# Tap weights of a deformable convolution in 32x32 TensorE tiles over two column tiles and two banks, and its horizontal weight made by ScalarE with Relu

## The chip, the cores and the metric

One Trainium2 chip, eight cores. Each core runs the same program on its own data (one image, half of the output channels); there is no exchange between cores. The metric is the time on the device, in microseconds (us), of the slowest of the eight cores.

## The reference

Input x is 4 x 128 x 128 x 128 (images, channels, rows, columns). A first layer works on the last 32 x 32 patch of each image (four rounds of a small attention, each with a statistical test that can stop them). The second layer is where the change lies:

```python
xd = relu(group_norm(conv1x1(x, w1)))            # 32 channels
offset = conv3x3(xd, w_off)                      # 18 planes: (dy, dx) for each of 9 taps
# for each tap k and pixel: py = y + ky + dy, px = x + kx + dx, bilinear sample of xd there (0 outside)
sampled = corner(y0, x0) + corner(y0, x0 + 1) + corner(y0 + 1, x0) + corner(y0 + 1, x0 + 1)
out1 = einsum('bckhw,ock->bohw', sampled, w_def) # 32 x 32 weights for each tap
out = relu(group_norm(conv1x1(out1 + xd, w3))) + x
```

## The kernel before

Everything is float32 but for the two operands of the offset selection (bfloat16). Phase 1 reads x from HBM in 16 steps (line 278), makes the 32 channels of xd before their norm and the first layer's patch. On the GpSimd queue it also loads the constants of phase 2, `fixed`, `sel`, `w36` and `wbd` (line 322), and waits for all four before it casts two of them. Phase 3 does not run in practice. Phase 2, `phase2`, is the stage of the change.

**Tiling.** The image is worked off in 8 chunks of 16 rows (`CHUNKS`). The 128 partitions are four strips of 32: as channels, strip q holds the columns from 28q on; the last 16 columns are cut by rows instead, four rows for each strip. So a chunk is 512 columns of 128 partitions: 448 (`MAIN`) and 64. Offsets are small, so a sample needs only three neighbouring rows (a = 0, 1, 2) and the columns near it.

**A slot** s is one tap of one chunk (9 in a chunk, 72 in all):
- TensorE, `offsets(s)` (line 1039): two matmuls select the tap's distances; `ps_d` (horizontal, line 1043) waits until ScalarE has read `ps_d` of slot s-1 (`away_ready`), `ps_y` (vertical, line 1045) until it has read `ps_y` of slot s-1 (`y_ready`). Both are one bank each, with no second buffer.
- ScalarE, `distance(s)` (line 956): away = |ps_d|. Then `fall(s)` (lines 961, 962): ydown = ps_y and ady = |ps_y|, which waits until the planes of slot s-2 are made.
- VectorE, `triangle(s)` (line 1117): hat = min(away, 1) - 1, the negative of the horizontal weight. GpSimd, `positive(s)` (line 901): hatp = -hat.
- VectorE, `weigh(s, a)` for a = 2, 1, 0 (lines 1133, 1127, 1125): three planes of weights; the last one waits for hatp and ends the slot (`planes_ready`).

**A set** u is three slots, the three kx of one ky. It is sampled in two steps n = 2u and 2u+1 (48 steps):
- TensorE, `sample(n)` (line 1081): 32 x 32 matmuls, four row tiles one after the other, of two column blocks of `BLOCKS` in turn (`PAIRS`: blocks 0 and 1 of 6 and 5 rows in the even step, blocks 2 and 3, 5 rows and the edge, in the odd one). `TURN` shifts the column tile of every second block by one, so that the two blocks of a step use different tiles and banks. Of one tile that makes 1,512 and 1,260 columns in the even step, 1,260 and 576 in the odd one, each column in two passes. It waits for the planes of the whole set.
- ScalarE, `keep(n)` (line 968): copies the sampled values from `ps_v` to `vs`.
- TensorE, `add_taps(n)` (line 1055): for each of the step's two blocks and each kx a full 128 x 128 matmul against a block-diagonal weight `wbd`, six in a step, of 168, 140, 140 and 64 columns by block, summed into one bank `ps_sum`. It stands in step n+2.

**Side work**, in a bank of its own, `ps_side`: `fill(use)` on TensorE and `drain(use)` on ScalarE. For each chunk a 3x3 convolution (`conv`, lines 1027, 1032) that makes the offsets of a later chunk, and two final 1x1 matmuls (`h`, line 1036), after `add_up` (lines 1149, 1151) has added xd to the sum. `drain` of an h is six ScalarE instructions (lines 947, 949), of the conv one (line 940). The offsets are then cut in three bfloat16 parts by GpSimd (`cut`) and put in place by 8 DMAs (`place_cuts`, line 849).

**Order.** Each engine's order is written out. TensorE in step n: the first of `taps_at(n)`'s slots (`offsets`), then `add_taps(n - 2)`, then the fills of `uses(n)`, then the second slot's `offsets` if there is one, then `sample(n)`. `taps_at` gives two slots (3u+4, 3u+5) for an even step and one (3u+6) for an odd one:

```python
for n in range(STEPS):
    for s in taps_at(n)[:1]:
        offsets(s)
    if n >= 2:
        add_taps(n - 2)
    for use in uses(n):
        fill(use)
    for s in taps_at(n)[1:]:
        offsets(s)
    sample(n)
```

ScalarE in step n: `distance`, `fall` of the first slot, `keep(n - 1)`, the drains of `uses(n)`, `distance`, `fall` of the second. `uses(n)` puts the conv at `CONV_STEP` (even steps, one in each chunk) and the two h at `H_STEP` and one step later. Before step 0 four slots are made ahead (`AHEAD`). After the last step come `add_taps` of the last two steps and the last chunk's two h.

Of the kernel before, what the change touches and what calls it, by code (L numbers as in the profile page):

```python
# [16 lines left out]
F32 = mybir.dt.float32  # L17
# [17 lines left out]
K = 3  # L35
# [35 lines left out]
TURN = (0, 1, 0, 1)  # L71
# [3 lines left out]
CONV_STEP = lambda t: max(0, 2 * K * (t - 1) - 2)  # L75
H_STEP = 2 * K + 2
# [3 lines left out]
ADD_AT = TAPS + 5  # L80
STORES = 2 * (CHUNKS + 1)
# [51 lines left out]
def phase1(nc, a, patch, xdp, xst, gn, h_all, first, last):  # L133
# [6 lines left out]
    with ExitStack() as ctx:  # L140
# [64 lines left out]
        wbd, sel2, w36, pxd, pyd, shifted, xw = first  # L205
# [60 lines left out]
        with nc.Block() as block:  # L266
# [29 lines left out]
            def _(pool):  # L296
# [24 lines left out]
                for dst, src in ((fixed, a["fixed"]), (sel32, a["sel"]), (w36[:, :, :], a["w36"]), (wbd[:, :, :, :], a["wbd"])):  # L321
                    pool.dma_start(dst, src).then_inc(first_loaded, 16)
# [410 lines left out]
def phase2(nc, patch, xdp, xst, gn, h_all, hstat, flag, xres, xres_ready, xown, out, out_stored, first, last):  # L733
# [6 lines left out]
    with ExitStack() as ctx:  # L740
        sb = lambda n, s, d=F32: ctx.enter_context(nc.sbuf_tensor(n, s, d))
        sem = lambda n: ctx.enter_context(nc.semaphore(n))
        wbd, sel2, w36, pxd, pyd, shifted, xw = first
# [8 lines left out]
        hatp = sb("hatp", [C, 2, BANK])  # L752
        planes = sb("planes", [C, PLANE_SETS, K, K, BANK])
        xT = sb("xT2", [C, 2, XW])
        vs = sb("vs", [C, K * BANK])
# [12 lines left out]
        (shifted_made, shifted_done, first_made, first_cleared, turned, shifted_loaded, xd_step, xd_made, xd_stored,  # L768
         side_filled, side_drained, cut_step, px_loaded, d_filled, y_filled, away_ready, y_ready, hat_ready, hatp_ready,
# [3 lines left out]
            "side_filled side_drained cut_step px_loaded d_filled y_filled away_ready y_ready2 hat_ready2 hatp_ready "  # L773
# [11 lines left out]
        V_AT = np.cumsum([0] + [K * width for width in WIDTHS]).tolist()  # L785
        SUM_AT = np.cumsum([0] + WIDTHS).tolist()

        def uses(n):

            found = [(("conv", 0), t) for t in range(1, CHUNKS) if n == CONV_STEP(t)]  # L790
            for b in range(2):
                if (n - H_STEP - b) % (2 * K) == 0 and n >= H_STEP + b:
                    found += [(("h", b), (n - H_STEP - b) // (2 * K))]
            return found

        FIRST_USES = [(("conv", 0), 0)]
        LAST_USES = [use for n in range(STEPS, STEPS + 2 * K) for use in uses(n) if use[0][0] == "h" and use[1] <= LAST]
# [20 lines left out]
        with nc.Block() as block:  # L818
# [65 lines left out]
            def _(pool):  # L884
# [11 lines left out]
                def positive(s):  # L896
# [4 lines left out]
                    in_turn(nc.gpsimd.tensor_scalar(hatp[:, s % 2, :], hat[:, s % 2, :], -1.0, 1.0, ALU.mult, ALU.mult), hatp_ready, s + 1)  # L901
# [16 lines left out]
                for s in range(SLOTS):  # L918
                    t, k = divmod(s, TAPS)
                    positive(s)  # L920
# [11 lines left out]
            def _(act):  # L932
                def drain(use):
# [7 lines left out]
                    else:  # L941
                        for m in range(2):
                            q, half = 2 * n + m, slice(OWN * m, OWN * m + OWN)
                            source = ps_side[half, 0:MAIN].rearrange("p (r x) -> p r x", x=STRIDE)
                            for ph in range(2):
# [4 lines left out]
                                                        ps_side[half, MAIN:].rearrange("p (r x) -> p r x", x=EDGE), ACT.Copy)  # L950
# [13 lines left out]
                def keep(n):  # L964
                    act.wait_ge(v_filled, n + 1)
                    at_least(act, taps_added, n - 1)
                    for g in PAIRS[n % 2]:
                        done = nc.scalar.activation(vs[:, V_AT[g]:V_AT[g + 1]], ps_v[:, g, 0:K * WIDTHS[g]], ACT.Copy)  # L968
# [19 lines left out]
                for s in range(AHEAD):  # L988
                    distance(s)
                    fall(s)  # L990
                for n in range(STEPS):
                    for m, s in enumerate(taps_at(n)):
# [3 lines left out]
                        fall(s)  # L996
                    if n:
# [3 lines left out]
                    for s in taps_at(n)[1:]:  # L1001
                        distance(s)
                        fall(s)
                keep(STEPS - 1)
# [10 lines left out]
            def _(pe):  # L1015
                def fill(use):
# [22 lines left out]
                def offsets(s):  # L1039
# [559 lines left out]
```

## Time and profile before

| what | us |
|---|---|
| median of the runs (3) | 487.77 (487.43 to 490.18) |
| the profiled execution, its own time | 486.6 |
| its span, core 7, the slowest | 485.0 |
| spans of the eight cores | 476.9 to 485.0 |
| mean granted TensorE clock of the cores | 0.888 to 0.908 |

The span runs from the first to the last instruction of a core; the rest of the execution's own time lies around it. Engines: PE is TensorE (PEld its weight loads), ACT ScalarE, DVE VectorE, POOL GpSimd, SPq the sync engine's queue. In the timeline a row is one instruction or several of one kind (xN), with its start, its length, and in brackets the idle time before it and what ended that. Matmuls overlap, so the time from one start to the next says what one costs. Each float32 matmul is two records, one for each pass. Phase 2 runs from 157 to 475 us in core 7, with its steady part from 204 to 449 us.

### The profile page before, as it was taken

To read this page: it belongs to the slowest core of one execution; us is meant where nothing else is said; L and a number is where in the kernel's file an instruction comes from. 1 tells how busy PE (TensorE), PEld (TensorE's weight loads), DVE (VectorE), ACT (ScalarE), POOL (GpSimd) and SP (SyncE) were. 2 spreads that over 40 slices of the span, in tenths; PEclk is the share of its full clock that TensorE was granted. 3 is DMA by queue.
4 is the path that set the end of the run, shared out by engine and by line. 5 is a ranking of instruction groups with operands and counts; after the bars stand their busy time and mean duration, and the time that the engine had idled before them with its cause. 6 is when DMAs were issued, how large, how long until landed. Compare 5 with 4: busy or idle time off the path is not lost.

```text
span 485.0 us, 18600 instructions; the slowest of 8 cores (476.9 to 485.0 us)
## 1 busy us (share of the span) xinstructions
PE 383.6 (79%) x8232; PEld 248.7 (51%) x8232; DVE 318.6 (66%) x588; ACT 229.4 (47%) x506; POOL 120.8 (25%) x128
## 2 busy tenths in 40 slices
PE   0766969796836438799999999999999999999300
PEld 0222534343212104578678677687787777878100
DVE  0224647573474737979679787797797887961281
ACT  1301304130202244656756866767658568672281
POOL 5000000501200014435244262272452532420000
PEclk9997979898585556999999999999999999999655
DMA  8997999999500680281802604406218021000056
GB/s 216 310 325 254 297 303 289 334 297 320 174 1 0 134 171 11 62 167 24 165 5 51 135 3 97 90 13 122 55 23 164 3 66 26 5 3 5 0 148 201
DMA packets 60917, 61.48 MB, mean 127 GB/s; under 512 B 34032, under 2 KB 49456, under 8 KB 60320
## 3 DMA queue, kind: packets, MB, share of 16 engines
q1 hardware_dynamic: 59792, 56.97, 44.7%
q0 software_dynamic: 464, 2.79, 1.7%
q8 instruction: 66, 1.08, 0.9%
q10 hardware_dynamic: 576, 0.48, 0.4%
q14 instruction: 19, 0.16, 0.1%
HBM read 51.33 MB, written 6.46 MB: 119 GB/s over the span
## 4 chain that ended last, share of the span: by engine, by line
PE 48%; ACT 5%; DVE 4%; issue 3%; SPq 2%; POOL 1%; DMA 1%; POOLq 0%; DVEq 0%; ACTq 0%
PE ps_v L1081 20%; PE ps_sum L1055 14%; PE ps_side L1027 4%; PE ps_d L1043 3%; PE ps_side L1036 3%; PE ps_y L1045 3%; DVE h_all L1217 2%; SPq L849 2%; ACT h_all L947 2%; ACT away L956 1%; ACT ady L962 1%; ACT ydown L961 1%; PE ps_side L1032 1%; DMA pxd<-cuts 0%; DMA pyd<-cuts 0%
## 5 line engine op out<-in xcount | busy, mean ns | idle before, releaser
L1081 PE MATMUL ps_v<-planes,xT 32*32 32x252 f32 (+5 forms) x5376 | 122.6, 301 | 0.5 <-issue 0.5
L901 POOL TENSOR_SCALAR hatp<-hat 128x512 f32<-128x512 f32 x72 | 67.8, 942 | 193.9 <-DVE hat L1117 187.4
L1081 PEld LDWEIGHTS ps_v<-planes,xT 32*32 32x32 f32 x5376 | 96.8, 104 | 33.2 <-issue 14.3
L1055 PEld LDWEIGHTS ps_sum<-vs,wbd 128*128 128x128 f32 x576 | 77.7, 190 | 7.7 <-issue 1.1
L1055 PE MATMUL ps_sum<-vs,wbd 128*128 128x140 f32 (+2 forms) x576 | 78.0, 285 | 1.5 <-issue 1.0
L956 ACT ACTIVATE away<-ps_d 128x512 f32<-128x512 f32 x72 | 43.5, 604 | 66.6 <-PE ps_d L1043 66.5
L1117 DVE TENSOR_SCALAR hat<-away 128x512 f32<-128x512 f32 x72 | 41.4, 575 | 46.7 <-ACT away L956 46.7
L1133 DVE SCALAR_TENSOR_TENSOR planes<-ydown,hat 128x512 f32<-128x512 f32 x72 | 65.6, 911 | 0.8 <-ACT ady L962 0.6
L1127 DVE SCALAR_TENSOR_TENSOR planes<-ady,hat 128x512 f32<-128x512 f32 x72 | 55.2, 767 | 0.0
L1125 DVE SCALAR_TENSOR_TENSOR planes<-ydown,hatp 128x512 f32<-128x512 f32 x72 | 49.4, 687 | 0.5 <-POOL hatp L901 0.5
L968 ACT ACTIVATE vs<-ps_v 128x504 f32<-128x504 f32 (+1 forms) x96 | 42.8, 515 | 7.1 <-PE ps_v L1081 7.1
L407 PE MATMUL ps_y<-xr,w_in 128*32 128x480 f32 x256 | 42.4, 691 | 3.9 <-issue 2.5
L961 ACT ACTIVATE ydown<-ps_y 128x512 f32<-128x512 f32 x72 | 43.0, 598 | 5.1 <-DVE planes L1125 4.5
L962 ACT ACTIVATE ady<-ps_y 128x512 f32<-128x512 f32 x72 | 43.6, 606 | 0.0
L1043 PE MATMUL ps_d<-pxd,sel 128*128 128x512 bf16 x72 | 28.9, 401 | 12.4 <-DMA pxd<-cuts 10.7
L531 DVE BATCH_NORM_STATS2 y2stat<-ps_y 128x6 f32<-128x480 f32 x32 | 21.1, 659 | 20.2 <-PE ps_y L407 19.9
L1045 PE MATMUL ps_y<-pyd,sel 128*128 128x512 bf16 x72 | 28.5, 396 | 4.5 <-ACT ady L962 3.6
L947 ACT ACTIVATE h_all<-ps_side 64x224 f32<-64x224 f32 x64 | 22.5, 351 | 14.0 <-PE ps_side L1036 13.4
L1027 PE MATMUL ps_side<-shifted,w 96*32 96x448 f32 x192 | 26.4, 646 | 3.1 <-ACT shifted L976 3.1
L426 PE MATMUL ps_k<-patch,proj 128*32 128x512 f32 x32 | 16.7, 650 | 14.8 <-DMA others<-in_patches 14.8
L319 POOL COPY shifted<-xres 32x2286 f32<-32x2286 f32 (+1 forms) x3 | 6.3, 2086 | 82.0 <-ACT xres L342 81.9
L342 ACT ACTIVATE xres<-ps_y 128x256 f32<-128x256 f32 x16 | 6.2, 385 | 42.8 <-PE ps_y L416 42.8
(216 smaller groups left out, 438.2 us busy)
## 6 DMA issues: line engine op xcount, KB each, us to landing
xr<-in_x SPq DMA_DIRECT2D x16, 1920.0 KB, 14.1
shifted<-xd_padded SPq DMA_DIRECT2D x21, 320.0 KB, 5.3
xres<-in_xown SPq DMA_DIRECT2D x16, 256.0 KB, 4.2
out<-h_all SPq DMA_DIRECT2D x14, 256.0 KB, 3.9
xw<-xd_padded SPq DMA_DIRECT2D x28, 80.0 KB, 3.5
xd_padded<-xres SPq DMA_DIRECT2D x4, 520.0 KB, 7.3
others<-in_patches SPq DMA_DIRECT2D x1, 1536.0 KB, 13.1
h_all<-in_sel POOLq DMA_DIRECT2D x1, 1152.0 KB, 7.7
```

Of the source, the lines that this page charges most:

```text
L901: in_turn(nc.gpsimd.tensor_scalar(hatp[:, s % 2, :], hat[:, s % 2, :], -1.0, 1.0, ALU.mult, ALU.mult), hatp_ready, s + 1)
L956: nc.scalar.activation(away[:, s % 2, :], ps_d[:, :], ACT.Abs).then_inc(away_ready, 1)
L961: nc.scalar.activation(ydown[:, s % 2, :], ps_y[:, :], ACT.Copy)
L962: nc.scalar.activation(ady[:, s % 2, :], ps_y[:, :], ACT.Abs).then_inc(y_ready, 1)
L1027: mm = nc.tensor.matmul(bank[WINDOW * q:WINDOW * q + WINDOW, 0:MAIN], w36[:, ky, :], shifted[:, HALO - 1 + ky:HALO - 1 + ky + ROWS, STRIDE ...
L1043: nc.tensor.matmul(ps_d[:, :], sel2[:, 0, k, :], pxd[:, t % 2, :], start=True, stop=True).then_inc(d_filled, 1)
L1045: nc.tensor.matmul(ps_y[:, :], sel2[:, 1, k, :], pyd[:, t % 2, :], start=True, stop=True).then_inc(y_filled, 1)
L1055: mm = nc.tensor.matmul(ps_sum[:, SUM_AT[g]:SUM_AT[g + 1]], wbd[:, TURN[g], K * ky + kx, :], vs[:, V_AT[g] + kx * WIDTHS[g]:V_AT[g] + (kx ...
L1081: mm = nc.tensor.matmul(out[IC * quad:IC * quad + IC], xT[part, t % 2, at + r * WINDOW:at + (r + 1) * WINDOW], moving, start=(r == i0 + ky ...
L1125: nc.vector.scalar_tensor_tensor(target, ydown[:, s % 2, :], 0.0, hatp[:, s % 2, :], ALU.max, ALU.mult).then_inc(planes_ready, 1)
L1127: nc.vector.scalar_tensor_tensor(target, ady[:, s % 2, :], -1.0, hat[:, s % 2, :], ALU.add, ALU.mult)
L1133: nc.vector.scalar_tensor_tensor(target, ydown[:, s % 2, :], 0.0, hat[:, s % 2, :], ALU.min, ALU.mult)
```

## The change

It has six parts.

1. `wbd` (four 32 x 32 blocks on a diagonal, two turns) becomes `wtap`, 32 columns wide; the load on the GpSimd queue goes from 2 x 9 x 128 to 9 x 32 columns.
2. `add_taps` takes a whole set: for each kx and each of the four row tiles two 32 x 32 matmuls, one of 232 columns (blocks 3 and 0) straight, one of 280 columns (blocks 1 and 2) to the tile one column further, each class with a bank of its own: 24 matmuls instead of 12. It is issued in odd steps only, from step 3 on, three steps after the set's first; the last set after the loop. `keep` writes `vs` in another column order.
3. The bank that `ps_side` had is given to the second class; side work shares the bank of `ps_y`. So a fill also waits for `fall` of the last slot issued, and `ps_y` waits for the last drain.
4. `triangle` moves from DVE to ACT, behind `fall`: hat = Relu(1 - away), now positive. POOL makes hatn = -hat (`negative`). DVE weighs a = 0 (with hat), then 1 and 2 (with hatn), and `planes_ready` comes with the last.
5. `add_up` reads the edge and two classes, three instructions instead of two; `count` moves from the first to the sixth slot of a chunk.
6. The conv goes three steps earlier and the h to steps 9 and 11 (and every sixth) instead of 8 and 9, so all of them fall in odd steps.

```diff
-TURN = (0, 1, 0, 1)
+TURN = (0, 1, 1, 0)
+COLUMNS_AT = (64, 232, 372, 0)
+CLASSES = ((0, 232, 0), (232, BANK, 1))
-CONV_STEP = lambda t: max(0, 2 * K * (t - 1) - 2)
-H_STEP = 2 * K + 2
+CONV_STEP = lambda t: max(0, 2 * K * (t - 1) - 5)
+H_STEP = 2 * K + 3
...
-        ps_sum = ctx.enter_context(nc.psum_tensor("ps_sum", [C, BANK], F32))
+        ps_sum = ctx.enter_context(nc.psum_tensor("ps_sum", [C, len(CLASSES), BANK], F32))
-        ps_side = ctx.enter_context(nc.psum_tensor("ps_side", [C, BANK], F32))
+        ps_side = ps_y
...
+                def triangle(s):
+                    act.wait_ge(away_ready, s + 1)
+                    at_least(act, hatn_ready, s - 1)
+                    at_least(act, planes_ready, s - 1)
+                    nc.scalar.activation(hat[:, s % 2, :], away[:, s % 2, :], ACT.Relu, bias=1.0, scale=-1.0).then_inc(hat_ready, 1)
...
                 def keep(n):
                     act.wait_ge(v_filled, n + 1)
-                    at_least(act, taps_added, n - 1)
+                    at_least(act, taps_added, n // 2)
...
                 def fill(use):
                     (kind, n), t = use
                     at_least(pe, side_drained, NUMBER[use] - 1)
+                    at_least(pe, y_ready, placed["y"])
+                    placed["side"] = NUMBER[use]
...
                     at_least(pe, y_ready, s)
+                    at_least(pe, side_drained, placed["side"])
+                    placed["y"] = s + 1
                     nc.tensor.matmul(ps_y[:, :], sel2[:, 1, k, :], pyd[:, t % 2, :], start=True, stop=True).then_inc(y_filled, 1)
...
-                def add_taps(n):
-                    u, pair = divmod(n, 2)
+                def add_taps(u):
                     t, ky = divmod(u, K)
-                    pe.wait_ge(v_kept, n + 1)
+                    pe.wait_ge(v_kept, 2 * u + 2)
...
+                    for kx in range(K):
+                        for r in range(4):
+                            for c, (lo, hi, turn) in enumerate(CLASSES):
+                                part, quad = slice(IC * r, IC * r + IC), (r - turn) % 4
+                                mm = nc.tensor.matmul(ps_sum[IC * quad:IC * quad + IC, c, lo:hi], wtap[part, K * ky + kx, :], vs[part, kx, lo:hi],
+                                                      start=(ky == 0 and kx == 0), stop=False, skip_group_check=True)
...
-                    if n >= 2:
-                        add_taps(n - 2)
+                    if n % 2 and n >= 3:
+                        add_taps((n - 3) // 2)
...
-                add_taps(STEPS - 2)
-                add_taps(STEPS - 1)
+                add_taps(SETS - 1)
```

## Rows read from the trace of the kernel before

**Rows 1.** Of the page, the costliest groups; columns as said there: busy us, mean ns | idle before.

```profile
L1081 PE MATMUL ps_v<-planes,xT 32*32 32x252 f32 (+5 forms) x5376 | 122.6, 301 | 0.5 <-issue 0.5
L901 POOL TENSOR_SCALAR hatp<-hat 128x512 f32<-128x512 f32 x72 | 67.8, 942 | 193.9 <-DVE hat L1117 187.4
```

**Rows 2.** Busy time by engine of two stretches; then granted clock, DMA share, GB/s.

```profile
48.00:72.00 24.00, 19.88 (x400) 10.10 (x392) 13.02 (x35) 5.88 (x12) 0.00 (x0) 0.89 1.00 303
303.67:336.70 33.03, 32.88 (x814) 24.61 (x815) 27.86 (x44) 22.66 (x53) 13.40 (x14) 1.00 0.36 73
```

**Rows 3.** The chain that ended last, in order of time, one chunk: start, us, what.

```profile
303.67 0.39 PE ps_y L1045
...
305.39 0.91 PE ps_side L1036 x2
...
309.11 1.57 PE ps_sum L1055 x12
...
336.70 0.39 PE ps_y L1045
```

**Rows 4.** Timeline of phase 2, a stretch of one chunk.

```profile
306.24 2.34 PE L1081 MATMUL ps_v<-planes,xT 32*32 32x84 f32 x104
...
310.61 0.96 PE L1027 MATMUL ps_side<-shifted,w 96*32 96x448 f32 x8
...
313.34 0.39 PE L1043 MATMUL ps_d<-pxd,sel 128*128 128x512 bf16 x1
...
318.44 2.34 PE L1081 MATMUL ps_v<-planes,xT 32*32 32x84 f32 x104
...
320.71 0.39 PE L1043 MATMUL ps_d<-pxd,sel 128*128 128x512 bf16 x1
...
320.93 0.38 PE L1045 MATMUL ps_y<-pyd,sel 128*128 128x512 bf16 x1
...
321.13 0.60 ACT L956 ACTIVATE away<-ps_d 128x512 f32<-128x512 f32 x1 [1.66 <-PE ps_d L1043]
...
321.63 0.59 ACT L961 ACTIVATE ydown<-ps_y 128x512 f32<-128x512 f32 x1
...
322.10 0.61 ACT L962 ACTIVATE ady<-ps_y 128x512 f32<-128x512 f32 x1
...
322.94 0.38 PE L1045 MATMUL ps_y<-pyd,sel 128*128 128x512 bf16 x1
...
323.25 2.76 PE L1081 MATMUL ps_v<-planes,xT 32*32 32x84 f32 x120
...
325.94 0.39 PE L1043 MATMUL ps_d<-pxd,sel 128*128 128x512 bf16 x1
```

**Rows 5.** ACT in the timeline, an h drained; then of its groups the Relu from SBUF.

```profile
300.12 0.71 ACT L947 ACTIVATE h_all<-ps_side 64x224 f32<-64x224 f32 x2 [0.43 <-PE ps_side L1036]
...
302.04 0.60 ACT L956 ACTIVATE away<-ps_d 128x512 f32<-128x512 f32 x1
...
L1012 ACT ACTIVATE h_all<-h_all,t 128x512 f32<-128x512 f32 x16 | 11.4, 801 | 1.8 <-DVE t L130 1.8
```

**Rows 6.** Timeline of the start of phase 2, first chunk.

```profile
184.32 1.72 PE L1027 MATMUL ps_side<-shifted,w 96*32 96x448 f32 x8
...
185.20 0.60 ACT L961 ACTIVATE ydown<-ps_y 128x512 f32<-128x512 f32 x1 [0.98 <-DVE planes L1125]
...
204.10 0.39 PE L1043 MATMUL ps_d<-pxd,sel 128*128 128x512 bf16 x1 [1.33 <-DMA pyd<-cuts]
```

**Rows 7.** PE in the timeline of phase 1, near its end; then the DMA issues.

```profile
125.25 0.64 PE L416 MATMUL ps_y<-xr,w_in 128*32 128x256 f32 x3 [2.07 <-issue]
...
wbd<-in_wbd POOLq DMA_DIRECT2D x1, 1152.0 KB, 11.3
```

**Rows 8.** The chain, the last two sets.

```profile
430.53 2.69 PE ps_v L1081 x112
...
446.19 3.11 PE ps_sum L1055 x24
```

More of the change, by code:

```diff
@@ L80 @@
 ADD_AT = TAPS + 5
+COUNT_AT = 5
 STORES = 2 * (CHUNKS + 1)
@@ L204, in phase1 @@
         wts = sb("wts", [B * IC, B * PATCH])
-        wbd, sel2, w36, pxd, pyd, shifted, xw = first
+        wtap, sel2, w36, pxd, pyd, shifted, xw = first
         sizes = np.cumsum([0, 2 * TAPS * C, BANK, PADROWS * PW, PPIX, PPIX, PPIX]).tolist()
@@ L742, in phase2 @@
         sem = lambda n: ctx.enter_context(nc.semaphore(n))
-        wbd, sel2, w36, pxd, pyd, shifted, xw = first
+        wtap, sel2, w36, pxd, pyd, shifted, xw = first
         w3, same, g3, b3, last_loaded = last
@@ L990, in _ @@
                     fall(s)
+                    triangle(s)
                 for n in range(STEPS):
@@ L996, in _ @@
                         fall(s)
+                        triangle(s)
                     if n:
@@ L1003, in _ @@
                         fall(s)
+                        triangle(s)
                 keep(STEPS - 1)
@@ L1015, in _ @@
             def _(pe):
+                placed = {"y": 0, "side": 0}
                 def fill(use):
@@ L1123, in weigh @@
                     if a == 0:
-                        dve.wait_ge(hatp_ready, s + 1)
-                        nc.vector.scalar_tensor_tensor(target, ydown[:, s % 2, :], 0.0, hatp[:, s % 2, :], ALU.max, ALU.mult).then_inc(planes_ready, 1)
-                    elif a == 1:
-                        nc.vector.scalar_tensor_tensor(target, ady[:, s % 2, :], -1.0, hat[:, s % 2, :], ALU.add, ALU.mult)
-                    else:
                         dve.wait_ge(hat_ready, s + 1)
@@ L1132, in weigh @@
                         at_least(dve, v_filled, 2 * (u - PLANE_SETS + 1))
[L1133 removed]
+                        nc.vector.scalar_tensor_tensor(target, ydown[:, s % 2, :], 0.0, hat[:, s % 2, :], ALU.max, ALU.mult)
+                    elif a == 1:
+                        dve.wait_ge(hatn_ready, s + 1)
+                        nc.vector.scalar_tensor_tensor(target, ady[:, s % 2, :], -1.0, hatn[:, s % 2, :], ALU.add, ALU.mult)
+                    else:
+                        nc.vector.scalar_tensor_tensor(target, ydown[:, s % 2, :], 0.0, hatn[:, s % 2, :], ALU.min, ALU.mult).then_inc(planes_ready, 1)
                 def turn(t):
@@ L1176, in _ @@
                 reach(0)
-                triangle(0)
                 for s in range(SLOTS):
                     t, k = divmod(s, TAPS)
-                    weigh(s, 2)
-                    weigh(s, 1)
-                    if s + 1 < SLOTS:
-                        triangle(s + 1)
-                    weigh(s, 0)
+                    for a in range(K):
+                        weigh(s, a)
                     for n in range(1, CHUNKS):
@@ L1554, in layout @@
     w36[..., 0:2 * TAPS] = woff.transpose(4, 2, 3, 1, 0).reshape(K, IC, K, 2 * TAPS)
-    wbd = np.zeros((4, IC, 2, TAPS, 4, IC), np.float32)
-    for q in range(4):
-        for n in range(2):
-            wbd[(q + n) % 4, :, n, :, q] = i["L1_conv_w_def"].reshape(IC, IC, TAPS).transpose(1, 2, 0)
+    wtap = np.tile(i["L1_conv_w_def"].reshape(IC, IC, TAPS).transpose(1, 2, 0), (4, 1, 1))
     quarters = np.arange(PIX).reshape(QUARTERS, QROWS // STEP_ROWS, STEP_ROWS, W)
```

65 lines of the change are left out of this document (29 added, 36 removed).

## The prediction

> **What bounds the kernel now.** I read the table of stretches first. One chunk takes 33.03 us, 303.67 to 336.70, and in it TensorE is busy 32.88, VectorE 27.86, ScalarE 22.66, GpSimd 13.40, at the full clock of 2.4 GHz [rows 2]. Then the chain of waits over the same chunk: it runs nearly all through TensorE, and it begins and ends with a `ps_y` matmul, 33.03 us apart [rows 3]. So a microsecond taken off TensorE counts only if nothing else is late in its place. The timeline shows what would be. From one first `ps_d` of an even step (320.71) its own work goes on with `ps_y` at +0.22, the taps, the second slot's `ps_d` and `ps_y` (322.94) and the sample (323.25), and the next step begins at 325.94 [rows 4]. Beside it ScalarE reads the first slot: away at +0.42, ydown at +0.92, ady at +1.39, done at +2.00 [rows 4]. The second `ps_y` may not start before that, since the bank has no double. It started at +2.23. The taps (1.57 us [rows 3]) cover a stall that is there without them.
>
> **The taps, cost.** The cost of a pass in 32x32 tiles follows from the two samples: from first start to the next step 2.69 us where the fullest tile has 1,512 columns (323.25 to 325.94), 2.27 where it has 1,260 (318.44 to 320.71), each in two passes [rows 4]. The difference, 0.42 us for 504 columns, is 0.83 ns for a column of a pass, and 0.17 us are left for start and end. The new taps of a set have 280 columns, 3 kx and 2 passes in the fullest tile: 1,680 x 0.83 ns + 0.17 = 1.57 us. They cost what one of the two old blocks of a set costs (1.57 [rows 3]); the other is what TensorE is spared.
>
> The Trainium skill speaks against this tiling: in "TensorEngine Tiling (Array Packing)", Restrictions and Gotchas, different row tiles cannot access the same PSUM bank simultaneously. The samples already have four row tiles that write one bank in different quarters, and their matmuls of 301 ns on average take 122.6 us for 5,376 [rows 1], some 13 in flight. The trace is against a serial order here, and the new taps have the same form.
>
> **Even step.** The taps leave it. The order is `ps_d`, `ps_y`, stall, `ps_y` of the second slot at +2.00 +0.05 for the handover, sample 0.31 later, sample 2.69: 5.05 us against 5.23 (320.71 to 325.94 [rows 4]). The gain is 0.18, and not 1.57, as ScalarE's three reads are on the path.
>
> **Odd step.** `ps_y` at +0.22, sample tiles 0.31 later (as 322.94 to 323.25), taps 1.57: over at 2.10. All odd steps of a middle chunk now hold a fill, and a fill must wait for ady, at +2.05 by the same three reads: no more than the taps. Then h, 0.92 (305.39 to about 306.31 [rows 3]) plus 0.1 to go back to small tiles, and the sample 2.27: 5.39, twice. The conv took 2.73 (310.61 to 313.34 [rows 4]); with 0.05 for the change of tiles 2.10 + 2.73 + 0.05 + 2.27 = 7.15.
>
> **A chunk**: 3 x 5.05 + 2 x 5.39 + 7.15 = 33.08 us, against 33.03. For some six chunks +0.3 us. Bounds: -0.4 a chunk if tile changes cost nothing and taps overlap the fill's wait; +1.6 if every shared-bank wait adds 0.2 to 0.3.
>
> **The other engines in that chunk.** ScalarE gets nine triangles. The nearest row is a Relu from SBUF of the same size, 16 in 11.4 us with 801 ns for one: 0.71 from start to start, while the three reads from PSUM lie 0.47 to 0.50 apart [rows 5, 4]. I take 0.71, bounds 0.47 and 0.80. In an h set: even step 0.42 + 1.47 + 0.71 + keep 0.7 + 2.18 for the second slot = 5.5; odd step from 5.5, 2.18 + keep 0.9 + drain 1.92 (300.12 to 302.04 [rows 5]) = 10.5. It is wanted again at 5.05 + 5.39 + 0.42 = 10.86. It just fits. VectorE loses nine of four instructions in a slot and has room. But its second plane now waits for GpSimd's negative, 0.94 us [rows 1], behind hat: about 2.4 us from hat to the end of the slot. The slot of an even step's first place has hat at 2.7 us and is done at 5.1; `fall` of the odd step wants it at 6.0. That hides it; where GpSimd's cuts or the turn stand ahead, 0.3 us are left.
>
> **Start of phase 2.** The conv of chunk 1 starts at 184.32, before ScalarE reads slot 4: ydown at 185.20, after waiting 0.98 for planes [rows 6]. With the shared bank the conv must wait for that slot's ady, done 0.47 + 0.61 after ydown: 186.3. All that follows the conv (x36, cuts, eight DMAs) is a chain, and at 204.10 TensorE sits idle for its landing, 1.33 us [rows 6]. So the delay is paid: +2.0 us; bounds 1.2 and 2.6, by whether VectorE's shorter slot or GpSimd's wait inside it is worth more there.
>
> **Phase 1.** The load of `wbd`, 1,152 KB [rows 7], becomes 144. At the 303 GB/s of the stretch with full DMA [rows 2] that is 3.4 us less traffic at its end. TensorE has 2.07 us of idle there whose end the profile gives as issue [rows 7]; whether that hangs on the traffic isn't shown. I take -0.7, bounds 0 and -3.4.
>
> **Tail.** The last two sets have no offsets to wait for. From 430.53 to the end of the taps, 446.19 + 3.11, are 18.77 us [rows 8], and the h ahead of it 0.92. After: 2.69; taps, h, sample 1.57 + 1.02 + 2.27; 2.69; the same 4.86; keep 0.85; taps and their latency 1.82: 17.8. -1.9, and +0.1 for `add_up`'s third instruction: -1.8. Bounds -2.6 and -1.0.
>
> **Sum**: +2.0 - 0.7 + 0.3 - 1.8 = -0.2 us. The profiled execution took 486.6 (span 485.0 and 1.6 around it): 486.4. The median of the runs is 1.2 above it, so I forecast 487.6.
>
> **Rivals.**
> 1. *Faster.* The instruction-side idle and the rest of the DMA stretch were due to `wbd`'s load (-3.4), the conv of chunk 1 is hardly later (+1.2), sharing the bank costs nothing (-0.4 x 6) and the tail gives -2.6: -7.2, about 480.5. For it: the load is the last big one of the stretch. Against it: the chunk's four terms hang on ScalarE's reads, which have their rows.
> 2. *Slower, ScalarE becomes the bound of an h set.* Place: `distance` after the drain. It decides from about 0.85 us a triangle, where the slack of 0.36 is used up. At 1.0 us (SBUF contention with VectorE and GpSimd) a set's ScalarE work is 0.9 longer and 0.5 of that is late, in 14 sets with h, and in the conv's set the second slot slips too: +7; with a startup of 2.6 +9.5, about 497. For it: ScalarE goes from 22.66 to 29 busy us in 33 [rows 2]. Against it: the SBUF Relu of rows 5 ran beside VectorE.
> 3. *Slower, the clock.* TensorE now idles 1.3 us of each even step. In a stretch with 83% busy the granted clock was 0.89 [rows 2]; idle in that stretch came in longer pieces. At 0.93 in the 245 us of phase 2, with two thirds of the path in TensorE, it costs 12 us: about 499.
> 4. *The tap matmuls of different row tiles run one after another.* 24 x 2 passes x 256 columns x 0.83 ns = 10.2 us for a set in place of 1.57: +207 us, about 695. It is the tiling rule named above; the samples of rows 1 and 4 contradict it.
>
> **How the numbers follow.** Forecast (no change, 483 to 492) 0.55; rival 1 0.20; rival 2 0.17; rival 3 0.07; rival 4 0.01. A measurement of this kernel can tell about 1%, 4.9 us. Faster by over 1%: 0.20; within: 0.56; slower: 0.24. The range of 8 in 10 goes from 480 (rival 1) to 498 (rival 2 and a part of 3).
>
> **What would show it right or wrong.** Right: in an even step the second `ps_y` starts just after ady of the first slot, and TensorE's idle before it is charged to ady, 1.2 us or more, 24 times; the taps of a set take 1.5 to 1.7 us; a chunk stays within 32.6 to 34; `ps_d` of chunk 1 comes near 206 at the same end of phase 1; Relu lies 0.7 before its follower. Wrong: a chunk of 31 or less, with VectorE or ScalarE slack I did not see; rows of ACT without idle time in h sets (rival 2); a granted clock under 1.00 between 240 and 440 us (rival 3); the end of phase 1 more than 2 us earlier (rival 1).

## The result, and the profile after

| what | us |
|---|---|
| before, median of 10 runs | 488.63 (485.98 to 499.43) |
| after, median of 10 runs | 566.18 (563.31 to 574.41) |
| ratio | 1.158, 95% interval 1.153 to 1.162 |
| the profiled execution of after, its own time | 562.6 |
| its span, core 7; of the eight cores | 560.7; 552.1 to 560.7 |
| mean granted TensorE clock of the cores | 0.841 to 0.856 |

The kernel is 16% slower. The forecast was 487.6, no change, with 480 to 498 as its range: wrong by 79 us. Some executions of any kernel here are slower on one half of the chip; ratios with an interval leave them out, ratios without one are between the medians of all executions.

The page of the kernel after, its costliest groups (busy us, mean ns | idle before), against [rows 1]:

```profile
L1099 PE MATMUL ps_v<-planes,xT 32*32 32x252 f32 (+5 forms) x5376 | 127.1, 304 | 1.5 <-issue 1.5
L903 POOL TENSOR_SCALAR hatn<-hat 128x512 f32<-128x512 f32 x72 | 64.4, 895 | 270.6 <-ACT hat L964 235.5
L1043 PE MATMUL ps_y<-shifted,w 96*32 96x448 f32 x192 | 38.1, 887 | 65.7 <-DMA shifted<-xd_padded 61.0
L964 ACT ACTIVATE hat<-away 128x512 f32<-128x512 f32 x72 | 47.3, 657 | 0.0
L1074 PE MATMUL ps_sum<-vs,wtap 32*32 32x280 f32 (+1 forms) x1152 | 40.3, 378 | 0.9 <-ACT vs L976 0.9
```

The samples (304 ns each, 301 before) and the negative (895 ns, 942 before) cost what they did, and the tap matmuls and the Relu have hardly any idle time before them. One group stands out: before the conv TensorE was idle for 65.7 us, 61.0 of them for the landing of its input `shifted`. The table of stretches, one chunk, its first 30 us and ten around the idle piece, against [rows 2] (busy us of TensorE, its weight loads, VectorE, ScalarE, GpSimd; then granted clock, DMA share, GB/s):

```profile
303.68:348.00 44.32, 32.07 (x886) 19.05 (x887) 22.37 (x34) 26.99 (x61) 13.29 (x13) 0.89 0.27 52
...
303.68:334.00 30.32, 27.09 (x716) 15.66 (x716) 14.69 (x20) 21.16 (x49) 10.48 (x10) 0.94 0.13 28
...
341.00:351.00 10.00, 3.00 (x24) 1.13 (x28) 2.09 (x4) 0.00 (x0) 0.00 (x0) 0.53 0.93 166
```

A chunk takes 44.32 us in place of 33.03. TensorE does 32.07 us of work in it, about as before (32.88). From 341 to 351 TensorE is busy for 3 us and VectorE for 2.09, and nothing else computes; the granted clock is 0.53 there, near the lower of its two levels (1.2 of 2.4 GHz). The chain of waits over the same chunk shows what it hangs on (start, us, what), against [rows 3]:

```profile
333.12 0.21 ACT ady L970
333.33 0.27 issue
333.60 0.49 ACT hat L964
334.11 0.85 SPq L851
...
339.93 0.76 SPq L851
340.73 0.56 SPq L829
341.34 0.54 SPq L829
341.92 5.94 DMA shifted<-xd_padded
348.00 1.72 PE ps_y L1043 x8
```

Eight `SPq L851` pieces, one for each DMA of `place_cuts`, then the conv input's own DMAs (L829), its landing, and the conv. The sync engine's queue in the timeline, first of the kernel after:

```profile
334.11 3.34 SPq L851 DMA_DIRECT2D pxd<-cuts  x4
337.49 3.20 SPq L851 DMA_DIRECT2D pyd<-cuts  x4
340.73 1.70 SPq L829 DMA_DIRECT2D shifted<-xd_padded  x3
342.47 6.30 SPq L840 DMA_DIRECT2D xw<-xd_padded  x8
```

and GpSimd's last cut of that chunk. By the code the eight wait for it, and it ends at 334.08, 0.03 before they start; the chain names the Relu (`hat L964`), which ended at about the same moment:

```profile
332.60 1.48 POOL L918 TENSOR_TENSOR cuts<-left,cuts 128x512 bf16<-128x512 f32 x1
```

The same queue in the kernel before, a view that was not read for the prediction:

```profile
322.80 3.34 SPq L849 DMA_DIRECT2D pxd<-cuts  x4
326.19 3.20 SPq L849 DMA_DIRECT2D pyd<-cuts  x4
329.43 2.64 SPq L827 DMA_DIRECT2D shifted<-xd_padded  x3
332.12 7.27 SPq L838 DMA_DIRECT2D xw<-xd_padded  x8
```

There the next conv comes at 310.61 [rows 4] + 33.03 = 343.64, and the last of its input is issued by 332.07 (329.43 + 2.64). With the 5.94 us that the landing takes above, it is there at 338.0, 5.6 us early. The change brought the conv three steps forward, 15.6 us by the steps of before in the table below, to 328.05, and left the load where it was, behind the eight DMAs of the chunk ahead, whose cuts come from a fixed place in GpSimd's order. These rows of before alone give a conv that is 10 us late. The idle piece of the conv in the timeline after, and the even and odd step behind it, against [rows 4]:

```profile
348.00 1.72 PE L1043 MATMUL ps_y<-shifted,w 96*32 96x448 f32 x8 [9.03 <-DMA shifted<-xd_padded]
...
352.63 2.34 PE L1099 MATMUL ps_v<-planes,xT 32*32 32x84 f32 x104
354.90 0.39 PE L1059 MATMUL ps_d<-pxd,sel 128*128 128x512 bf16 x1
...
356.07 0.38 PE L1059 MATMUL ps_d<-pxd,sel 128*128 128x512 bf16 x1 [0.56 <-ACT away L958]
356.96 0.39 PE L1063 MATMUL ps_y<-pyd,sel 128*128 128x512 bf16 x1 [0.51 <-ACT ady L970]
357.27 2.76 PE L1099 MATMUL ps_v<-planes,xT 32*32 32x84 f32 x120
359.97 0.39 PE L1059 MATMUL ps_d<-pxd,sel 128*128 128x512 bf16 x1
360.20 0.38 PE L1063 MATMUL ps_y<-pyd,sel 128*128 128x512 bf16 x1
360.50 1.64 PE L1074 MATMUL ps_sum<-vs,wtap 32*32 32x232 f32 x48
362.08 1.13 PE L1052 MATMUL ps_y<-sums,w3r 128*128 128x512 f32 x2
```

The conv waits 9.03 us and then needs 4.63 us (348.00 to 352.63) instead of 2.73 [rows 4], since the clock is still at half. The even step is as forecast: second `ps_y` 2.06 after the first `ps_d`, 5.07 in all; taps 1.58 us.

Over all cores, the time of each step of a middle chunk, steps 18 to 23 (from one step's first `ps_d` to the next, median of the eight cores, us; worked out from the traces). The chunk is the sum of the six medians, before rounding. The first column is the even step 6m; the conv is in column 2, 5 or 6. The names are those of the experiments below:

```
                             6m  6m+1  6m+2  6m+3  6m+4  6m+5   chunk
before                     5.23  4.13  6.09  5.37  8.07  4.13   33.03
forecast for after         5.05  7.15  5.05  5.39  5.05  5.39   33.08
after                      5.07 18.14  5.07  5.44  5.07  5.44   44.23
early conv in before       5.23 20.49  6.09  5.37  5.23  4.13   46.55
loads ahead                5.07  7.11  5.07  8.61  5.86  5.44   37.15
loads ahead, one row       5.07  7.11  5.07  6.83  5.86  5.44   35.37
conv at its old step       5.07  4.29  5.07  5.44  8.70  5.44   34.00
conv one step later        5.07  6.53  5.07  5.94  5.07  7.18   34.86
shared bank in before      5.23  4.13 10.12  5.40  8.71  4.13   37.73
```

### The profile page after: what moved, and what is told of

Same layout as the page of the kernel before. It is cut to its first block, busy times and chain, and to the rows that moved or that the text cites. A ratio compares the mean times of both kernels' runs of the same rounds, so it can differ in the third digit from the quotient of the medians.

```text
span 560.7 us, 19831 instructions; the slowest of 8 cores (552.1 to 560.7 us)
## 1 busy us (share of the span) xinstructions
PE 372.9 (66%) x8808; PEld 205.6 (37%) x8808; DVE 275.5 (49%) x524; ACT 263.9 (47%) x578; POOL 119.0 (21%) x128
## 4 chain that ended last, share of the span: by engine, by line
PE 37%; SPq 9%; DMA 7%; issue 6%; ACT 5%; DVE 4%; POOL 1%; ACTq 0%; POOLq 0%; DVEq 0%
PE ps_v L1099 19%; SPq L851 8%; DMA shifted<-xd_padded 6%; PE ps_y L1043 5%; PE ps_sum L1074 5%; PE ps_y L1052 3%; PE ps_d L1059 2%; ACT ady L970 2%; DVE h_all L1227 2%; PE ps_y L1063 2%; SPq L829 1%; ACT ydown L969 1%; PE ps_y L1048 1%; ACT hat L964 1%; ACT h_all L949 1%
## 5 line engine op out<-in xcount | busy, mean ns | idle before, releaser
L1138 DVE SCALAR_TENSOR_TENSOR planes<-ydown,hat 128x512 f32<-128x512 f32 x72 | 57.1, 793 | 137.3 <-ACT hat L964 135.6
L903 POOL TENSOR_SCALAR hatn<-hat 128x512 f32<-128x512 f32 x72 | 64.4, 895 | 270.6 <-ACT hat L964 235.5
L1043 PE MATMUL ps_y<-shifted,w 96*32 96x448 f32 x192 | 38.1, 887 | 65.7 <-DMA shifted<-xd_padded 61.0
L1141 DVE SCALAR_TENSOR_TENSOR planes<-ady,hatn 128x512 f32<-128x512 f32 x72 | 49.5, 688 | 25.2 <-POOL hatn L903 25.2
L1143 DVE SCALAR_TENSOR_TENSOR planes<-ydown,hatn 128x512 f32<-128x512 f32 x72 | 54.5, 757 | 0.0
L964 ACT ACTIVATE hat<-away 128x512 f32<-128x512 f32 x72 | 47.3, 657 | 0.0
L942 ACT ACTIVATE x<-ps_y 128x512 f32<-128x512 f32 x8 | 4.8, 597 | 90.1 <-PE ps_y L1048 90.1
L1074 PE MATMUL ps_sum<-vs,wtap 32*32 32x280 f32 (+1 forms) x1152 | 40.3, 378 | 0.9 <-ACT vs L976 0.9
L1043 PEld LDWEIGHTS ps_y<-shifted,w 96*32 96x32 f32 x192 | 7.2, 165 | 70.0 <-issue 70.0
L1074 PEld LDWEIGHTS ps_sum<-vs,wtap 32*32 32x32 f32 x1152 | 26.0, 104 | 11.7 <-issue 8.9
L430 PE MATMUL ps_k<-patch,proj 128*32 128x512 f32 x32 | 16.8, 650 | 15.4 <-DMA others<-in_patches 15.4
```

The lines of the kernel that those rows point to most:

```text
L903: in_turn(nc.gpsimd.tensor_scalar(hatn[:, s % 2, :], hat[:, s % 2, :], -1.0, 1.0, ALU.mult, ALU.mult), hatn_ready, s + 1)
L964: nc.scalar.activation(hat[:, s % 2, :], away[:, s % 2, :], ACT.Relu, bias=1.0, scale=-1.0).then_inc(hat_ready, 1)
L1043: mm = nc.tensor.matmul(bank[WINDOW * q:WINDOW * q + WINDOW, 0:MAIN], w36[:, ky, :], shifted[:, HALO - 1 + ky:HALO - 1 + ky + ROWS, STRIDE ...
L1074: mm = nc.tensor.matmul(ps_sum[IC * quad:IC * quad + IC, c, lo:hi], wtap[part, K * ky + kx, :], vs[part, kx, lo:hi], start=(ky == 0 and kx ...
L1138: nc.vector.scalar_tensor_tensor(target, ydown[:, s % 2, :], 0.0, hat[:, s % 2, :], ALU.max, ALU.mult)
L1141: nc.vector.scalar_tensor_tensor(target, ady[:, s % 2, :], -1.0, hatn[:, s % 2, :], ALU.add, ALU.mult)
```

## The experiments

The kernel before is run again beside each group of kernels on their chip: 496.2 us beside the first four, 495.1 beside the next four, 494.2 to 494.6 beside the last three. Ratios are to those. A range of chunks is over the middle chunks, worked out as in the table.

**1. Loads ahead of the cuts.** In the changed kernel, the conv's input is issued ahead of the chunk's cuts:

```diff
                 for t in range(LAST):
-                    place_cuts(t + 1)
                     if t + 2 <= LAST:
                         load_shifted(t + 2)
+                    place_cuts(t + 1)
+                    if t + 2 <= LAST:
                         load_strips(t + 2)
```

> The changed kernel with one edit in the sync engine's queue: the three loads of the conv's input (shifted) of a chunk are issued before the eight DMAs that place the cuts, not behind them. Theory 1 (the conv, moved three steps earlier, waits for its own input, whose loads stand in the queue behind the placing of the cuts; 61 us of such waits in the trace): the wait ahead of the conv goes in every chunk, a chunk falls from 44.3 to 33 to 34 us, and with the clock no longer falling in the wait the total is 487 to 493 us. Rival 2 (the wait is there because side work now shares ps_y's bank and must wait for ScalarE): little changes, 555 to 566. Rival 3 (the lower clock of 0.85 is a cause of its own, not a consequence of the waits): the wait goes but the clock stays low, 505 to 520.

Measured: 525.06 us (522.0 to 526.3), 1.058 of before. The wait for `shifted` is gone (conv step 7.11 in the table), and with it 11 us of a chunk: the load's place in the queue was its cause. Half clock between 205 and 445 us falls with it, from 55 to 65 us a core to 7 to 35. But the chunk is 37.15, not 33 to 34, and the time misses the 487 to 493 expected: steps 6m+3 and 6m+4, which the edit doesn't touch, go from 5.44 and 5.07 to 8.61 and 5.86. In the timeline of core 2 that time is idle before matmuls whose operands are long there:

```profile
260.01 2.19 PE L1100 MATMUL ps_v<-planes,xT 32*32 32x84 f32 x94
265.09 0.51 PE L1100 MATMUL ps_v<-planes,xT 32*32 32x48 f32 x10 [2.88 <-issue]
```

A sample is broken off after 94 of its 104 matmuls; the releaser is "issue", nothing that the profile shows. I call these issue pieces: over 0.45 us, ahead of a matmul of a sample or of the taps, between 205 and 445 us. Their idle time sums to 11.3 to 15.4 us a core (mean 13.4), against 0 to 1.5 in before and 0.7 to 1.4 in after. Counted from the start of the matmul ahead to the start of the next, as the expectations below have it, the mean is 17.7 us.

**2. The conv at its old step.** The changed kernel, one line:

```diff
-CONV_STEP = lambda t: max(0, 2 * K * (t - 1) - 5)
+CONV_STEP = lambda t: max(0, 2 * K * (t - 1) - 2)
```

> The changed kernel with the conv back at its old step (even, three steps later) and nothing else; it still shares ps_y's bank. Theory 1: the loads have landed by then, the wait is gone, and what is left is the price of a conv between the two slots of an even step: it waits for ady (2.05), takes 2.7, is drained (0.65) before the second ps_y; a chunk of 33.6 us, 489 to 495 in all. Rival 2 (shared bank): still over 540.

Measured: 507.14 us (500.7 to 537.1), 1.022 of before. One line takes back six sevenths of the loss. The chunk is 34.0; 33.6 and 489 to 495 us were expected, and where the rest lies is said under "Off in size" below.

**3. The early conv alone**, in the kernel before:

```diff
-CONV_STEP = lambda t: max(0, 2 * K * (t - 1) - 2)
+CONV_STEP = lambda t: max(0, 2 * K * (t - 1) - 5)
```

> The kernel before with one constant changed: the conv three steps earlier. Own bank for side work, old taps, triangle on VectorE. Theory 1: it gets the same wait, some 9 us in each of six chunks, and the clock falls in it: 540 to 560 us. Rival 2 (shared bank): 486 to 490, as before.

Measured: 572.98 us, ratio 1.156 (1.148 to 1.163), against 1.158 for the whole change. More than the 540 to 560 us expected, and the same line alone makes a loss as large as the whole change, with full-array taps, `ps_side` in its own bank and the triangle on VectorE. The parts don't simply add up: the conv's step is even longer here (20.49 against 18.14 in the table). The trace has the same wait, here in core 5:

```profile
304.14 1.72 PE L1027 MATMUL ps_side<-shifted,w 96*32 96x448 f32 x8 [11.00 <-DMA shifted<-xd_padded]
```

**4. The triangle back on VectorE**, on top of experiment 1, with the order of the planes and the sign of before:

```diff
...
+                    nc.vector.tensor_scalar(hat[:, s % 2, :], away[:, s % 2, :], 1.0, -1.0, ALU.min, ALU.add).then_inc(hat_ready, 1)
...
-                    nc.scalar.activation(hat[:, s % 2, :], away[:, s % 2, :], ACT.Relu, bias=1.0, scale=-1.0).then_inc(hat_ready, 1)
```

> As e1_load_ahead, and the triangle back on VectorE in its old form and order (min, add, with the negative made positive by GpSimd). My sum said that ScalarE has 0.36 us to spare in the tightest set, so that the triangle costs nothing there: within 3 us of e1_load_ahead. Rival (ScalarE is the bound of an h set with nine triangles more): 5 us or more faster than e1_load_ahead. Rival (VectorE was a bound with them): slower by 5 or more.

Measured: 521.96 us (520.6 to 525.5), within 1% of experiment 1. ScalarE's Relu is not what is left.

**5. Loads spaced out.** Experiment 1, but a load waits for the samples of an earlier step, so that it doesn't come together with the strips and the chunk's image:

```diff
                 def load_shifted(t):
+                    if t >= 2:
+                        sp.wait_ge(v_filled, 2 * K * (t - 2) - 2) if t > 2 else None
```

> The previous kernel with the loads ahead of the cuts, but the conv's input is now loaded only when the samples of an earlier step are done, so that it does not come together with the strips and the image of the chunk. Theory (the instruction fetch of TensorE waits behind the bunched data transfers): the idle pieces charged to issue inside samples and taps shrink from some 20 us a core to under 8, the half-clock time after them with it, a middle chunk goes from 37 us to 34 to 35, and the time from about 525 to 510 to 516. Rival (the fetches are late for another reason, for instance the number of small instructions in the chunk): the idle pieces and the chunk stay as they were, 523 to 528.

Measured: 527.93 us, ratio 1.068 (1.058 to 1.078). A miss for the theory as it was put: the issue pieces are 14.1 to 19.5 us a core (mean 17.1), more than in experiment 1. That loads come bunched is not the cause. The DMA queues of core 2 around one idle piece (3.74 us, 264.45 to 268.19) said more. Its view over 255 to 270, busy tenths in 40 slices:

```profile
DMA  0000100000000004699867589999400000000020
```

The load is alone there (260.7 to 265.3), and TensorE's instruction fetches, pieces of 16 KB, started at

```
252.5  256.9  265.7  269.5
```

8.8 us apart around the load, 4.4 before it and 3.8 behind. My reading: the fetch that was due near 261 came when the load was over, and TensorE ran out of instructions in the sample. The next experiment tests whether the traffic is what holds it back.

**6. The same instructions, without the traffic.** Experiment 1, but from chunk 3 on the three loads bring one row each:

```diff
-                        sp.dma_start(shifted[IC * n:IC * n + IC, :, :], xdr[:, row:row + ZROWS, n:n + W]).then_inc(shifted_loaded, 16)
+                        rows = ZROWS if t < K else 1
+                        sp.dma_start(shifted[IC * n:IC * n + IC, 0:rows, :], xdr[:, row:row + rows, n:n + W]).then_inc(shifted_loaded, 16)
```

> The kernel with the loads ahead of the cuts, but from chunk 3 on each of the three loads of the conv's input brings one row in place of all its rows, so the offsets of those chunks are computed from old data. All instructions, their order and their waits stay; only the traffic goes. Theory (TensorE's instruction fetch waits behind this load, and the engine runs dry inside samples and taps): the fetches come again every 4 to 5 us, the idle pieces charged to issue go from some 18 us in the steady part of a core to under 6, a middle chunk from 37 to 34 to 35 us. Rival (the pieces come from the order of instructions or from another traffic): they stay over 14 us, and the chunk over 36.5.

Measured: 510.85 us, ratio 1.036 (1.027 to 1.045). The issue pieces fall to 2.3 to 6.6 us a core (mean 5.1 against 13.4; from start to start 8.9 against 17.7), the middle chunks to 34.2 to 35.4. Where the load was, the queues of core 2 (256 to 268 us) now hold only fetches:

```profile
DMA packets 3, 0.05 MB, mean 4 GB/s; under 512 B 0, under 2 KB 0, under 8 KB 0
## 3 DMA queue, kind: packets, MB, share of 16 engines
q8 instruction: 3, 0.05, 1.7%
```

They start at 257.2, 260.8 and 264.7. In experiment 1 the same stretch has one (q8), and the load (with the end of the strips and of the image ahead of it):

```profile
DMA packets 2111, 1.45 MB, mean 121 GB/s; under 512 B 80, under 2 KB 2000, under 8 KB 2109
## 3 DMA queue, kind: packets, MB, share of 16 engines
q1 hardware_dynamic: 2109, 1.43, 58.8%
q8 instruction: 1, 0.02, 0.6%
```

Instructions, order and waits are the same, so the load's traffic is behind half to six tenths of these pieces. The rest stays, from start to start more than the theory allowed (under 6 of some 18). After 274.4 the strips come and the next fetch is at 281.7, so they may hold back fetches too; with the strips left in, this wasn't separated.

**7. Fewer instructions.** Experiment 1 without nearly all tap matmuls:

```diff
-                    for kx in range(K):
-                        for r in range(4):
-                            for c, (lo, hi, turn) in enumerate(CLASSES):
+                    for kx in range(K if ky == 0 else 1)[:1]:
+                        for r in range(4 if ky == 0 else 1):
+                            for c, (lo, hi, turn) in enumerate(CLASSES if ky == 0 else CLASSES[:1]):
```

> The kernel with the loads ahead of the cuts, but nearly all tap matmuls are left out: of the 24 of a set 8 stay in a chunk's first set and 1 in the two others, so out1 is incomplete. Theory (TensorE runs out of instructions where a dense run of short matmuls meets a late fetch): with some 60 fewer matmuls a chunk the issue gaps shrink, and a middle chunk goes from 37 to about 33 us. Rival (the gaps come from the transfers alone): the gaps stay, and a chunk goes down only by the taps that are on the path, 1.6 us, to 35.5.

Measured: 508.57 us, 1.027 of before; issue pieces 3.9 to 9.5 us a core (mean 6.9 against 13.4), a middle chunk 34.1 to 35.5. Between the two expectations: the pieces halve with fewer instructions, but don't go. So both the traffic and the number of instructions bear on them; neither edit alone takes them away.

**8. The taps' price.** Experiment 2 with the same matmuls left out.

> The changed kernel with the conv at its old step and nearly all tap matmuls left out in the same way, so out1 is incomplete. Theory (the taps of a set with an h in it stand beside ScalarE's three reads, which the fill waits for anyway; only the plain odd step pays for them): a middle chunk goes from 34.0 to about 32.4 us, the time down by 10 to 13 us. Rival (all taps are on TensorE's path): 4.7 us a chunk, to 29.3, the time down by 35.

Measured: 490.70 us, ratio 0.985 (0.977 to 0.992), against 507.14 with the taps. A chunk takes 32.7 to 33.1 against 34.0. So the taps of a middle chunk, 4.7 us of TensorE, are worth 1.0 to 1.3 us: they stand beside ScalarE's three reads, but for the plain odd step (4.29 to 3.04). The rival's 29.3 is out. The whole run gained 16 us, more than the 10 to 13 expected, as the taps also cost 2.4 us in the three slots behind chunk 1's first `ps_d` and 3.5 us behind the last `ps_d` (medians of the cores). In a middle chunk of this order, taps made cheaper still could gain no more than the 1.0 to 1.3.

**9. The shared bank alone**, in the kernel before:

```diff
-        ps_side = ctx.enter_context(nc.psum_tensor("ps_side", [C, BANK], F32))
+        ps_side = ps_y
...
+                    at_least(pe, y_ready, placed["y"])
+                    placed["side"] = NUMBER[use]
...
+                    at_least(pe, side_drained, placed["side"])
+                    placed["y"] = s + 1
```

> The kernel before, with one thing changed: the side work shares the bank of ps_y, with the waits for it. Theory: the start of phase 2 is 2.0 us later, and in each chunk the second slot's ps_y of the steps with a fill waits for ScalarE's drain, two h and one conv, some 0.9 each: a chunk goes from 33.0 to 35 to 36 us and the time up by 15 to 20 us. Rival (the drain is beside other work of TensorE): the time within 3 us of before, and the price of the changed kernel comes from elsewhere.

Measured: 525.69 us, ratio 1.064 (1.056 to 1.071), a chunk of 36.7 to 38.2. More than expected, at the expected place, the second slot behind an h in an even step:

```profile
315.78 1.10 PE L1040 MATMUL ps_y<-sums,w3r 128*128 128x512 f32 x2
316.71 0.38 PE L1047 MATMUL ps_d<-pxd,sel 128*128 128x512 bf16 x1
319.09 0.39 PE L1051 MATMUL ps_y<-pyd,sel 128*128 128x512 bf16 x1 [2.00 <-ACT h_all L949]
319.41 4.44 PE L1087 MATMUL ps_v<-planes,xT 32*32 32x84 f32 x120
```

The drain of an h is six instructions, and `ps_y` waited 2.00 us for them, not 0.9. The sample behind it takes 4.44 us in place of 2.76 [rows 4], as the granted clock is at half from 319.5 to 322.9. Both together are most of what step 6m+2 gains, from 6.09 to 10.12. With both h in odd steps, as in the change, that wait is not there (5.44). So the shared bank costs 6% by itself. The chunk of experiment 2, which has that bank, the h in odd steps and the new taps, is 34.0 against 37.7 here.

**10. Relu on ScalarE alone**, in the kernel before:

```diff
+                    nc.scalar.activation(hat[:, s % 2, :], away[:, s % 2, :], ACT.Relu, bias=1.0, scale=-1.0).then_inc(hat_ready, 1)
...
-                    weigh(s, 2)
-                    weigh(s, 1)
-                    if s + 1 < SLOTS:
-                        triangle(s + 1)
-                    weigh(s, 0)
+                    for a in range(K):
+                        weigh(s, a)
```

> The kernel before with part 4 of the change alone: the horizontal weight is made by ScalarE as Relu(1 - away) behind fall, GpSimd makes its negative, VectorE weighs rows 0, 1, 2. Theory (TensorE is the bound, the other engines have room): a middle chunk stays at 33.0 us, its Relu 0.64 to 0.71 before its follower, and the time is within 1% of before. Rival (ScalarE's reads come later by the Relu and the planes with them): a chunk of 34 us or more, 494 us and up where before has 488.

Measured: 494.39 us, ratio 0.998 (0.993 to 1.003), a chunk of 33.03 as before. The part is free, and gains nothing.

**11. The conv one step later than its old one**, in an odd step again, and the second h four steps behind the first:

```diff
-CONV_STEP = lambda t: max(0, 2 * K * (t - 1) - 5)
+CONV_STEP = lambda t: max(0, 2 * K * (t - 1) - 1)
...
-                if (n - H_STEP - 2 * b) % (2 * K) == 0 and n >= H_STEP + 2 * b:
-                    found += [(("h", b), (n - H_STEP - 2 * b) // (2 * K))]
+                if (n - H_STEP - 4 * b) % (2 * K) == 0 and n >= H_STEP + 4 * b:
+                    found += [(("h", b), (n - H_STEP - 4 * b) // (2 * K))]
```

> The changed kernel with the conv in the odd step that lies one after its old step (four steps after its place in the change), and the second h four steps after the first instead of two, so that all fills are in odd steps again and the conv's input has time to land. Theory (all the rest of the change goes as the sum has it): even steps 5.07, the two with h 5.44, the conv's 7.1 to 7.2, a chunk of 33.2 to 33.8 where the conv at its old step makes 34.0; the offsets arrive four steps after the conv, about 20 us, with a wait of at most 0.5. Start 2 us later than before. The time is 1.5 to 2.5% over before. Rival (the chain from the conv to the placed offsets is longer than four steps): ps_d or ps_y of a chunk's first slot waits for the DMA, and a chunk takes over 34.5 us.

Measured: 510.18 us, ratio 1.028 (1.022 to 1.035). The offsets do arrive within four steps, and the conv step is 7.1 to 7.2. But the middle chunks are 34.5 to 35.1. That is the number of the rival and not its cause: in core 2 TensorE waits 2.2 us in all for the placed offsets between 205 and 445. The second h now waits in step 6m+1 (6.53, not 5.44), and the end, from step 40 on, is 5 us longer than in before, with the last h two steps later. In core 2:

```profile
294.82 1.48 POOL L918 TENSOR_TENSOR cuts<-left,cuts 128x512 bf16<-128x512 f32 x1
...
297.36 0.69 DVE L1141 SCALAR_TENSOR_TENSOR planes<-ady,hatn 128x512 f32<-128x512 f32 x1 [0.51 <-POOL hatn L903]
...
299.16 0.60 ACT L969 ACTIVATE ydown<-ps_y 128x512 f32<-128x512 f32 x1 [1.02 <-DVE planes L1143]
...
299.66 0.59 ACT L970 ACTIVATE ady<-ps_y 128x512 f32<-128x512 f32 x1
...
300.35 1.10 PE L1052 MATMUL ps_y<-sums,w3r 128*128 128x512 f32 x2 [1.05 <-issue]
```

From top to bottom: a cut keeps GpSimd, so hatn, VectorE's planes and with them ScalarE's ydown come late, and the h, which by the code waits for ady, as it shares the bank, starts 0.10 after ady is done. No version that computes the whole output beat the kernel before.

## Why the prediction was wrong, point by point

**The step that failed** is the conv's part of the odd step: "The conv took 2.73 (310.61 to 313.34); with 0.05 for the change of tiles 2.10 + 2.73 + 0.05 + 2.27 = 7.15." It moved the fill three steps and counted only its matmuls. Its input, three DMAs, stands in SP's queue behind the eight of `place_cuts`, and those behind GpSimd's last cut, and neither moved. The step took 18.14 instead of 7.15: 9.03 us of wait, and 1.9 more for the conv at half clock behind it (the two figures from core 7). The conv steps 1, 7, 13, 19, 25 and 31 are together 72 us above 7.11 each (medians of the cores); all steps 0 to 41 add up to 75.5 us more than in before, and the cores' median span grew by 73.9. Experiment 3 shows that this line alone makes a loss of that size, experiment 1 that 7.11 is what the step takes once the load is ahead. The range failed with it: none of the rivals had a late input, and the only wait counted for the fill was that for the bank.

**Rival 3**, the clock, was right that idle time of TensorE can cost clock, and wrong on the place: no half clock came from the idle time of even steps (they keep 5.07 in the table). It came with the conv's wait, in the steady part five pieces of 10.2 us at 0.5 in seven of the eight cores, 51 us in all. It is a part of the same loss, not another: experiment 1 takes most of it away.

**Right by their rows:**
- Even step 5.05: 5.07. The gain is 0.16 (0.18 forecast), and not the 1.57 of the taps that left it, and the timeline shows the reason: `ps_d` of the second slot waits 0.56 us for away, `ps_y` 0.51 for ady. The sign that was named, 1.2 us or more charged to ady alone, did not come in that form. Experiment 8 shows the same cover in odd steps.
- h step 5.39: 5.44. Taps of a set 1.57: 1.58, so row tiles that write one bank in different quarters do overlap (rival 4 out). The Trainium skill, "TensorEngine Tiling (Array Packing)", Restrictions and Gotchas, says that different row tiles cannot access the same bank at once. A serial order would have made it 10.2 by the sum under rival 4; the trace is against it.
- Without the load's wait, the steps of experiment 1 and of after give 3 x 5.07 + 2 x 5.44 + 7.11 = 33.2 us for a chunk, against the sum's 33.08.
- Tail: from the sample at 507.67 to the end of the last taps at 525.18 are 17.5 us; the forecast was 17.8.

**A term mis-sized without effect:** ScalarE's Relu (rival 2) takes 0.52 us from start to start, not 0.71, with a mean of 657 ns on the page. That left more slack than forecast, and experiment 10 prices the Relu at nothing. Its rows in the timeline after:

```profile
355.82 0.59 ACT L969 ACTIVATE ydown<-ps_y 128x512 f32<-128x512 f32 x1
356.30 0.61 ACT L970 ACTIVATE ady<-ps_y 128x512 f32<-128x512 f32 x1
356.77 0.64 ACT L964 ACTIVATE hat<-away 128x512 f32<-128x512 f32 x1
357.29 0.75 ACT L976 ACTIVATE vs<-ps_v 128x420 f32<-128x420 f32 x2
```

**Off in size:** the start of phase 2. +2.0 was forecast for it; with the conv at its old step `ps_d` of chunk 1 comes 2.4 us later after the first `ps_d` than in before (30.9 against 28.5). The three slots behind it take 2.9 longer again, 15.1 against 12.2, for which no term stood. These two, the 1.0 of each of six chunks with its conv in an even step, and 2 less for the tail make some 9 us, most of the 11 that experiment 2 leaves.

**Not settled:** phase 1. The first `ps_d` came at 172.7 us in before and 171.2 in after (medians of the cores), which fits the -0.7 as well as nothing: in the experiments, on other chips, that median lies anywhere from 174.8 to 178.9 with the changed kernel's phase 1, and from 173.7 to 177.3 with that of before. Nor is it shown why some of the issue pieces of experiment 6 remain.

## What to carry to other kernels

A step that is moved forward takes its inputs' transfers along: before an operation is moved, follow each of its operands to the queue that brings it, read when that DMA is issued now (329.43, for a use at 343.64), and see what stands ahead of it in order. A long wait of TensorE costs more than its length, by the work that runs at half clock behind it (here 1.9 us behind 9.03, and 1.7 behind 2.00 in experiment 9). And where a large saving stands beside another engine's reads of a bank without a double, leave the saved work out in an experiment first: here the taps of a middle chunk were worth 1.0 to 1.3 us of their 4.7.

## What the hardware showed that was not expected

- Data traffic can hold up TensorE's instructions. They come in pieces of 16 KB by DMA. In core 2 of before, these start 3.4 to 6.3 us apart where no load of the conv's input is near. In experiment 5 the load of three times 320 KB went with a gap of 8.8 us (starts 256.9 and 265.7), and a sample broke off for 3.74 us. The Trainium skill, "DMA: Bandwidth & Descriptors", Issuing engines are not separate DMA queues, says that transfers started by different engines share the same 16 DMA engines and interleave. Here the load and the fetch are in queues of their own (q1 and q8), and the fetch came out behind the load. In the kernel before the same load also spreads fetches (starts 261.2 and 268.2 in core 2), but the issue pieces sum to 1.5 us at most. There the load falls beside the full-array taps and the conv, which use few instructions for their time; that this is why is likely, and no run separates it.
- In the chunk shown the half clock set in 2.7 us into the conv's wait and lasted 10.2 us (341.7 to 351.9), 3.9 of them behind the wait. Seven of the eight cores have the same length in each of the middle chunks, the eighth 6.8 to 13.7. In core 2 of experiment 1 idle pieces of 2.6 to 4.5 us each had 6.8 us of half clock with them, and in core 1 of experiment 9 all six waits of 1.9 to 2.0 us ahead of `ps_y` had 3.4 us behind them; in core 0 only the first had. The waits of 0.51 and 0.56 us in an even step had none.
